# Down projection of tiles 1 to 7 by seven block products in place of eight

### What does this kernel compute?

```python
def reference(x, W_qkv, W_out, w_gate, w_up, w_down):   # x: 16 x 2048 x 1024
    # windowed attention: 16 heads of 64, windows of 128, one window back, rotary q and k
    x = layernorm(x + attention(x, W_qkv) @ W_out)
    wg, wu, wd = (w * (1 / 127) for w in (w_gate, w_up, w_down))  # int32, 3072 hidden
    h = silu(x @ wg.T) * (x @ wu.T)                               # 3072 columns
    return layernorm(x + h @ wd.T)                                # 1024 columns
```

### What does the change do?

For a pair of windows (w, w + 2), the hidden chunks 0 to 11 and 12 to 23, and the two halves of the output columns, the down projection is a product of 2 x 2 blocks. The change does it with seven block products of 12 matmuls where there were eight, from sums and differences of blocks on either side; 14 products make a tile. Products accumulate upon each other in a bank (only products 2, 6 and 7 start a bank anew), and each running sum is taken to one block of the output with a sign. ScalarE copies it to SBUF (`take`), VectorE adds it to the row (`add`); for the last tile VectorE adds from PSUM. The forms of `h` are made by VectorE in the gate stage (`sum_h`, the first `form_1` and `form_6`) and in the attention stage. Four forms of the weights replace `wd` in place during the gate stage of tile 1, three more are kept in DRAM as bf16 and come in through the `gu` buffers as five products' worth of three loads of 512 KB in each attention stage from tile 2 on (`stream`); for the last tile they are loaded in its gate stage. Tile 0 keeps its eight products.

```diff
+SEQ = [(2, 0), (6, 0), (1, 0), (5, 0), (3, 0), (4, 0), (7, 0), (7, 1), (6, 1), (1, 1), (2, 1), (3, 1), (5, 1), (4, 1)]
+TAIL = [(6, 0), (2, 0), (1, 0), (5, 0), (3, 0), (7, 0), (4, 0), (7, 1), (6, 1), (2, 1), (1, 1), (5, 1), (3, 1), (4, 1)]
+NK = NT - 1
+KC = HC // 2
+TARGET = {1: (1, 1, -1), 2: (0, 1, -1), 3: (0, 1, 1), 4: (0, 0, 1), 5: (1, 1, 1), 6: (1, 0, -1), 7: (1, 0, 1)}
+FORMS_NEEDED = {(6, 0): 4, (1, 0): 4, (3, 0): 5, (1, 1): 6, (6, 1): 7, (3, 1): 8}
+STREAM = [(6, 0), (3, 0), (7, 1), (6, 1), (3, 1)]
+STREAMED = {(6, 0): 0, (3, 0): 1, (7, 0): 2, (7, 1): 2, (6, 1): 3, (3, 1): 4}
+SCRATCH = {6: 0, 3: 1, 7: 2}
+ROWS = [0, 2, 3, 1]
...
+def product_bank(k, i):
+    m, pair = order_of(k)[i]
+    if k == NK - 1:
+        return 7 if m in (2, 5, 7) or (m, pair) == (4, 1) else 6
+    return 7 if m in (2, 5) or (m, pair) == (7, 0) else 6
...
+        def h_form(k, m, pair):
+            if m == 2:
+                return h4[:, 0:KC, pair, :]
+            if m == 4:
+                return h4[:, KC:HC, pair, :]
+            if m == 7:
+                return h4[:, KC:HC, pair + 2, :]
+            if m == 5:
+                return h4[:, 0:KC, pair + 2, :]
+            if pair == 1:
+                return {1: h4[:, 0:KC, 0, :], 6: h4[:, 0:KC, 2, :], 3: h4[:, KC:HC, 0, :]}[m]
+            if m == 3:
+                return by_chunk(yfb[:, 0:1536])
+            if k == NK - 1:
+                return by_chunk(turnb[:, 0:1536] if m == 6 else turnb[:, 2048:3584])
+            return by_chunk(x16b[:, 0:1536] if m == 6 else x16b[:, 1536:3072])
...
+        part_buf = [turn.ap().bitcast(F32)[:, 1024 + 512 * i:1536 + 512 * i] for i in range(2)]
...
+            def product(k, i, c0=0, c1=KC):
+                m, pair = order_of(k)[i]
+                t, tail, n = k + 2, k == NK - 1, 14 * k
+                streamed = STREAMED.get((m, pair))
+                if c0 == 0:
+                    if (m, pair) in FORMS_NEEDED:
+                        e.wait_ge(G["hform"], 8 * k + FORMS_NEEDED[m, pair])
+                    if m == 5:
+                        e.wait_ge(G["hsum"], KC * (k + 1))
+                    if k == 0 and i == 0:
+                        e.wait_ge(G["wform"], 24)
+                    if tail:
+                        if i >= 2:
+                            e.wait_ge(G["m_ad"], n + i - 1)
+                        if m in (6, 3):
+                            e.wait_ge(G[f"tail{m}"], 48)
+                    elif i in (6, 7):
+                        e.wait_ge(G["r1"], 8 * t + i - 5)
+                    elif i == 10:
+                        e.wait_ge(G["r1"], 8 * t + 4)
+                    elif i >= 2:
+                        e.wait_ge(G["m_cp"], n + {2: 2, 3: 1, 4: 3, 5: 5, 8: 8, 9: 9, 11: 10, 12: 11, 13: 12}[i])
+                for c in range(c0, c1):
+                    if streamed is None:
+                        x, half = {1: (c, 0), 2: (c, 1), 4: (KC + c, 0), 5: (KC + c, 1)}[m]
+                        rhs = wd3[:, x, 512 * half:512 * half + 512]
+                    elif tail and m != 7:
+                        rhs = tail_home[m][:, 512 * c:512 * c + 512]
+                    else:
+                        r = stream_slot(t, c // 4 if tail else 3 * streamed + c // 4)
+                        if c % 4 == 0:
+                            e.wait_ge(gu_ld[r % 3], 16 * (r // 3 - 3))
+                        rhs = gu[r % 3][:, 512 * (c % 4):512 * (c % 4) + 512]
+                    mm = e.matmul(out=bank(product_bank(k, i)), lhsT=h_form(k, m, pair)[:, c, :], rhs=rhs,
+                                  start=(c == 0 and m in (2, 6, 7)), stop=(c == KC - 1), skip_group_check=True)
+                    if c in (3, 7) and streamed is not None and not tail and (m, pair) != (7, 0):
+                        mm.then_inc(G["used"], 1)
+                if c1 == KC:
+                    mm.then_inc(G["m_mm"], 1)
...
+                    if t > 1:
+                        k = t - 2
+                        if p == 0:
+                            product(k, 0)
+                        scores(t, 2 * p + 1)
+                        if p == 0:
+                            product(k, 1)
+                        elif p == 1:
+                            product(k, 2)
+                            product(k, 3, 0, 6)
+                        elif p == 2:
+                            product(k, 3, 6, KC)
+                            product(k, 4)
+                        elif p == 3:
+                            product(k, 5)
+                            outp(t, 0)
+                        elif p == 4:
+                            product(k, 6)
+                            product(k, 7)
+                        elif p == 5:
+                            product(k, 8)
+                            outp(t, 1, (0,))
+                            product(k, 9)
+                            outp(t, 1, (1,))
+                        elif p == 6:
+                            product(k, 10)
+                            product(k, 11)
+                        elif t < NT - 1:
+                            product(k, 12)
+                            product(k, 13)
+                            outp(t, 2)
+                        else:
+                            product(k, 12)
+                            outp(t, 2)
+                        continue
...
+            def take(k, i):
+                n = 14 * k + i
+                e.wait_ge(G["m_mm"], n + 1)
+                if i >= 2:
+                    e.wait_ge(G["m_ad"], n - 1)
+                e.copy(out=part_buf[i % 2], in_=bank(product_bank(k, i))).then_inc(G["m_cp"], 1)
...
+            def sum_h(t, hc):
+                e.wait_ge(G["h"], 24 * t + hc + 1)
+                e.tensor_tensor(out=h_sb[:, hc * TILE + 256:(hc + 1) * TILE],
+                                in0=h_sb[:, hc * TILE + 256:(hc + 1) * TILE],
+                                in1=h_sb[:, hc * TILE:hc * TILE + 256], op=ALU.add).then_inc(G["hsum"], 1)
+            def form_1(k, pair, nth, c0=0, c1=KC):
+                if c0 == 0 and pair == 0 and k < NK - 1:
+                    e.wait_ge(G["v_mm"], 8 * (k + 3))
+                if pair == 1:
+                    e.wait_ge(G["m_mm"], 14 * k + order_of(k).index((2, 0)) + 1)
+                    e.wait_ge(G["hform"], 8 * k + nth - 1)
+                e.wait_ge(G["hsum"], KC * k + c1)
+                e.tensor_tensor(out=h_form(k, 1, pair)[:, c0:c1, :], in0=h4[:, c0:c1, pair + 2, :],
+                                in1=h4[:, KC + c0:KC + c1, pair + 2, :], op=ALU.subtract).then_inc(G["hform"], 1)
...
+            def form_6(k, pair, nth, c0=0, c1=KC):
+                if pair == 1:
+                    e.wait_ge(G["m_mm"], 14 * k + order_of(k).index((5, 0)) + 1)
+                e.wait_ge(G["hform"], 8 * k + nth - 1)
+                e.tensor_tensor(out=h_form(k, 6, pair)[:, c0:c1, :], in0=h4[:, c0:c1, pair, :],
+                                in1=h_form(k, 1, pair)[:, c0:c1, :], op=ALU.subtract).then_inc(G["hform"], 1)
...
+            def form_w(n):
+                c, step = 2 * (n // 4), n % 4
+                w11, w12 = wd3[:, c:c + 2, 0:512], wd3[:, c:c + 2, 512:1024]
+                w21, w22 = wd3[:, KC + c:KC + c + 2, 0:512], wd3[:, KC + c:KC + c + 2, 512:1024]
+                if n == 0:
+                    e.wait_ge(G["form_st"], 16 * 9)
+                if step == 0:
+                    e.tensor_tensor(out=w21, in0=w21, in1=w22, op=ALU.subtract).then_inc(G["wform"], 1)
+                elif step == 1:
+                    e.tensor_tensor(out=w12, in0=w11, in1=w12, op=ALU.subtract).then_inc(G["wform"], 1)
+                elif step == 2:
+                    e.wait_ge(G["wform"], n)
+                    e.tensor_tensor(out=w11, in0=w11, in1=w22, op=ALU.add).then_inc(G["wform"], 1)
+                else:
+                    e.wait_ge(G["wform"], n)
+                    e.tensor_tensor(out=w22, in0=w11, in1=w12, op=ALU.subtract).then_inc(G["wform"], 1)
...
+            def add(k, i):
+                m, pair = order_of(k)[i]
+                part, half, sign = TARGET[m]
+                w, tail, n = pair + 2 * part, k == NK - 1, 14 * k + i
+                row, hs = row_buf(k, w), slice(half * 512, (half + 1) * 512)
+                among = same_target(k, i)
+                if not tail and (m, pair) in ((2, 0), (6, 0), (7, 1)):
+                    e.wait_ge(row_st(w), {0: 32 + 32 * k, 2: 16 * k, 3: 32 + 16 * k}[w])
+                if tail and (m, pair) in ((2, 0), (7, 1)):
+                    e.wait_ge(row_st(w), 32 + 32 * k if w == 0 else 32 + 16 * k)
+                e.wait_ge(G["m_mm"] if tail else G["m_cp"], n + 1)
+                if among[0] < i:
+                    e.wait_ge(G["m_ad"], 14 * k + among[0] + 1)
+                kept = w == 1 and not tail
+                if kept:
+                    e.wait_ge(G["y1"], k + 1)
+                e.scalar_tensor_tensor(out=row[:, hs], in0=bank(product_bank(k, i)) if tail else part_buf[i % 2],
```

(180 more changed lines are left out.)

377 lines of the change are left out of this document (282 added, 95 removed).

### What does the profiler show before the change?

How to read it: one execution, slowest core, us unless ns; L and a number is a source line. 1 busy time by engine, 2 the same in 40 slices (tenths; PEclk the granted TensorE clock), 3 DMA queues, 4 the chain that set the end, 5 groups by cost and what they waited for, 6 DMA issues and landing times.

```text
span 1556.0 us, 24118 instructions; the slowest of 8 cores (1551.5 to 1556.0 us)
## 1 busy us (share of the span) xinstructions
PE 1524.3 (98%) x8888; PEld 725.9 (47%) x8888; DVE 623.9 (40%) x1041; ACT 462.8 (30%) x679; POOL 213.5 (14%) x398
## 2 busy tenths in 40 slices
PE   6899999999999999999999999999999999999998
PEld 2444445444454444544445444454445444455444
DVE  0663127423364323632247322572326623266213
ACT  1542233322333223332233322433224322233110
POOL 7002120011101111011110121101111011100100
PEclk9999999999999999999999999999999999999999
DMA  9998985498856989379883898748987489783911
GB/s 150 203 195 157 159 128 111 87 174 155 141 97 97 173 154 142 79 123 167 151 136 70 144 172 143 122 90 136 173 142 129 86 140 170 123 143 80 166 26 55
DMA packets 126531, 205.68 MB, mean 132 GB/s; under 512 B 56528, under 2 KB 64848, under 8 KB 126416
## 3 DMA queue, kind: packets, MB, share of 16 engines
q0 software_dynamic: 62624, 157.31, 64.4%
q1 hardware_dynamic: 63792, 46.82, 11.9%
HBM read 316.81 MB, written 16.78 MB: 214 GB/s over the span
## 4 chain that ended last, share of the span: by engine, by line
PE 95%; DMA 2%; ACT 1%; DVE 1%; issue 0%; POOL 0%; SPq 0%; DVEq 0%; ACTq 0%; POOLq 0%
PE sc L536 42%; PE dn L421 21%; PE dn L490 7%; PE dn L334 5%; PE pvb L334 5%; PE dn L341 3%; PE pvb L341 2%; PE sc L334 2%; PE sc L382 2%; PE pvb L401 2%; DMA wv<-wv_d 1%; DMA gu<-wgu_d 1%; PE sc L341 1%; DMA rotb<-qraw 0%; ACT wd L666 0%
## 5 line engine op out<-in xcount | busy, mean ns | idle before, releaser
L536 PE MATMUL sc<-y_fm,gu 128*128 128x512 bf16 (+1 forms) x2656 | 585.8, 376 | 1.9 <-DMA gu<-wgu_d 1.5
L536 PEld LDWEIGHTS sc<-y_fm,gu 128*128 128x128 bf16 x2656 | 258.5, 98 | 310.4 <-issue 2.8
L901 DVE TENSOR_TENSOR h_sb<-pt,sc 128x512 bf16<-128x512 bf16 x190 | 130.6, 688 | 622.3 <-PE sc L536 590.0
L421 PE MATMUL dn<-wd,h_sb 128*128 128x512 bf16 x1512 | 337.7, 379 | 0.0
L701 ACT ACTIVATE pt<-sc,consts 128x512 bf16<-128x512 f32 x190 | 130.6, 688 | 321.2 <-PE sc L536 321.1
L421 PEld LDWEIGHTS dn<-wd,h_sb 128*128 128x128 bf16 x1512 | 142.6, 98 | 169.7
L666 ACT ACTIVATE pt<-sc,consts 128x1024 f16<-128x1024 f32 x112 | 129.7, 1201 | 214.9 <-PE sc L382 214.9
L1044 POOL DMA_DIRECT2D gu<-wgu_d x165 | 87.7, 531 | 612.0 <-PE sc L536 571.9
L490 PE MATMUL dn<-wo,attn_fm 128*128 128x512 f16 x496 | 112.1, 379 | 0.0
L862 DVE SCALAR_TENSOR_TENSOR r<-dn,consts,y_tm 128x512 f32<-128x512 f32 x62 | 46.6, 751 | 107.7 <-PE dn L421 107.7
L805 DVE TENSOR_TENSOR pt<-pt,mask 128x1024 f16<-128x1024 f16 x112 | 74.6, 686 | 22.8 <-ACT pt L666 21.3
(11 more groups left out here) (167 smaller groups left out, 1160.4 us busy)
## 6 DMA issues: line engine op xcount, KB each, us to landing
gu<-wgu_d POOLq DMA_DIRECT2D x165, 512.0 KB, 6.8
qk<-wqk_d POOLq DMA_DIRECT2D x96, 256.0 KB, 7.4
out_tm<-r SPq DMA_DIRECT2D x31, 512.0 KB, 3.5
rotb<-qraw SPq DMA_DIRECT2D x224, 64.0 KB, 5.6
xt<-x_tm POOLq DMA_DIRECT2D x30, 256.0 KB, 6.1
x<-x_fm POOLq DMA_DIRECT2D x14, 512.0 KB, 13.0
wd<-wgu_d POOLq DMA_DIRECT2D x12, 512.0 KB, 70.3
wd<-wd_d POOLq DMA_DIRECT2D x24, 256.0 KB, 10.8
```

Of the source, the lines that this page charges most:

```text
L421: mm = e.matmul(out=bank(D_BANK[p]), lhsT=h_sb[:, hc * TILE + w * 128:hc * TILE + (w + 1) * 128], rhs=wd[:, hc * 1024 + half * 512:hc * 10 ...
L536: mm = e.matmul(out=bank(b0 + part)[:, w0 * 128:w1 * 128], lhsT=wt[:, part * 1024 + dc * 128:part * 1024 + (dc + 1) * 128], rhs=y_fm[:, dc ...
L901: e.tensor_tensor(out=h_sb[:, hc * TILE:(hc + 1) * TILE], in0=a_sb[hc % 2], in1=bank(gu_bank(t, hc) + 1), op=ALU.mult).then_inc(G["h"], 1)
```

### What were the times without the change?

| what | value |
| --- | --- |
| median of three runs | 1560.21 us |
| profiled execution, span of its slowest core | 1556.0 us (cores: 1551.5 to 1556.0 us) |
| TensorE matmul busy | 1524.3 us, 98% |
| VectorE busy | 623.9 us, 40% |
| ScalarE busy | 462.8 us, 30% |
| share of TensorE in the chain that ended last | 95% |
| granted TensorE clock, mean of each core | 0.997 or 0.998 |
| DMA queue q0, share of 16 engines' span | 64.4% |
| DMA queue q1, share of 16 engines' span | 11.9% |
| HBM read / written | 316.81 MB / 16.78 MB |

### Did it help?

Change in run time: +6.4%.

The changed kernel took 1656.43, 1661.0 and 1663.51 us. Against the kernel before, the ratio is 1.0641, with a 95% interval of 1.0618 to 1.0664: some 100 us slower, where a gain of 18 us had been forecast. (A fourth run of each, 1751.9 us of the changed kernel and 1654.99 us of the one before, was in the slower state that some executions of any kernel here show, and is left out.) The profiled execution took 1654.6 us.

What follows compares the result with a forecast made beforehand. TensorE was taken to bound the kernel everywhere after the start: 1560 us less 36 us of matmuls gives 1524, and about 18 us lost to new waits gives 1542 us, with a range of 1528 to 1564 us.

Steps and rivals of the forecast that it cites:

- The saving: Down projection, tiles 1 to 7: 24 of 192 matmuls a tile fall away, 168 x 0.213 = 36 us in all.
- VectorE at 85 to 90 per cent and waits for running sums: Attention stage: near 10 us more VectorE work fills it to 85 to 90 per cent; TensorE waits for running-sum copies.
- The wait for the first form, about 1 us a tile: After the last gate chunk, the first form stands between VectorE and the second product, about 1 us a tile.
- The streamed loads: Attention stage: 15 loads of 512 KB a tile on queues 42.9 and 21.3 per cent taken; part of 18 us lost.
- The rival, 1584 us: Six tiles: loads take 6.5 us, five streamed products wait about 2 us each, 10 us a tile; 1584 us; slower 0.18.

### Why was the prediction wrong?

**The main cause.** The seven-product form needs three weight blocks that this kernel does not keep on the chip, and fetches them again in every attention stage: 15 loads of 512 KB, 7.5 MB, in a stage whose DMA queues were already 64% taken. With all the copies, adds and forms kept but each of those loads cut to 16 KB that nothing reads, the kernel took 1.0094 times the time before instead of 1.0641. So the streamed loads cost about 5.5%, some 85 us. The traces show two large parts of it. TensorE waited 46.5 to 60.1 us by core for the loads, 58.2 us on core 4. And its matmuls ran at a lower clock behind those gaps: the same 8,708 matmuls kept it busy 1520.7 to 1529.7 us, and 1498.7 to 1505.0 us with the small loads, some 22 us. A third loss, 15.4 to 33.1 us of waiting for the transposed attention, came with the change but is for the most part not the stream's: with the small loads 15.0 to 22.1 us of it stayed. It belongs to the input loads, below.

**The saving: right in the count, and most of it seen in the stages.** 24 matmuls fewer a tile were to save 5.1 us each, 36 us in all. With the stream as good as away and the input loads placed later, stages of 77.5 us (76.6 in one) came down to 73.2 to 75.1 us on core 2, 2.4 to 4.3 us each; the tail after the last gate chunk fell from 41.5 to 38.2 us.

**VectorE at 85 to 90 per cent and waits for running sums: too high, and another wait.** This was given as the first cost. With the stream as good as away, in a stage of 73.5 us, VectorE was busy for 54.75 us, 74%. Of the 10 us more that were forecast some 7 came (47.93 us in the stage before, on another core). Over that whole stage VectorE had been busy 47.93 of 76.60 us, 63%; the 20 us that the prediction read, with 15.36 us, 77%, were a fuller part of such a stage. For a running sum TensorE waited less than 1 us at a time, a few times in the whole kernel. But VectorE's order did cost: with the loads out of the way, 0.5 to 1.7 us a stage before the second half of an output projection, 7.4 us in six stages. In the changed kernel this does not show, because the waits for DMA are longer.

**The wait for the first form, about 1 us a tile: too high.** In the changed kernel 1.2 us stood before the first product once, in tile 2, for the last weight form, and 1.8 us before the tail for its first form.

**The streamed loads: the step that failed.** The prediction saw that they come on top of queues taken to 42.9 and 21.3 per cent, and that some have little more than 4 us from the release of a buffer to its use, and then gave 2 to 3 us a tile to all new waits together. It had not set the landing time against that gap: a gate load took 6.5 us to land in that stretch, more than 4. In the changed kernel the gap before the ninth of the 14 products was 2.8 us in every stage of the slowest core, and TensorE waited 2.7 to 4.3 us at its end. The loads of one stage landed 9.2 us after issue in the median, and the waits for them came to 9.7 us a tile (58.2 over six, on core 4). Cut to a quarter of the bytes, the loads landed in 5.1 us in the median and still left 34.7 us of waits, so the gap is too short even for smaller loads. The Trainium skill, DMA: Bandwidth & Descriptors, section Anatomy of one DMA, gives about 2.0 us fixed and the bytes at 436 GB/s on top, which makes an estimate of 3.2 us for 512 KB. The shortest landing here, 3.5 us, is near it; the median of 8.3 us in the whole run is 5 us above it.

**The rival, 1584 us: the loads priced rightly, two terms left out.** It priced 10 us a tile of waits for loads, and 9.7 were measured. It left out the clock, some 32 to 40 us in all (TensorE's busy time hardly moved where 36 us of matmuls had gone), and the wait for the transposed attention, 15.4 to 33.1 us by core. The prediction named no transfer that the loads could hold up. That the stream alone can hold the transposes up was seen with the full loads made but no product waiting for them: the time was 1.0752, and 123.2 us of waits for the transposed attention stood on the slowest core, where before there had been none. The Trainium skill, Trainium Kernel Development and Optimization, section Key Constraints, says that transfers issued from different queues run on the same 16 DMA engines and interleave. The traces agree: the loads are issued on GpSimd's queue and the transposes on SyncE's, and the median landing of the transposes went from 4.0 us before to 9.9 us in that run.

**Not priced at all: what the buffers that the forms use push aside.** The forms live in the input buffer, so the next tile's input loads start in the middle of the stage, when the first window's attention is being turned. With small unread loads, 2.1 to 3.4 us of wait stood there in each stage of the slowest core; with the input loads started later it went in tiles 2 to 6, and the kernel came from 1.0094 to 0.9968. In the changed kernel itself the same move gave 1.0504 in place of 1.0641. That even 0.9968 is not the full saving of 2.3% has four parts on core 2: the last stage, 72.1 us where 60.3 was to be had (67 to 76 us by core); 9.2 us in the stages of tiles 2 to 6, nearly all of it waits for VectorE; a slower stage of tile 1, 81.2 us against 77.5 (77.5 to 81.2 by core), in which the weight forms are stored in DRAM; and 1.8 us in the tail. In the last stage gate loads stand beside the transposes; how much of the loss each of them and the stores of the weight forms has was not tried.

### What carries over to other kernels?

An exchange of matmuls for traffic is priced in the stage where the traffic runs: the bytes added against what the DMA engines have left there, and for each load the time from the release of its buffer to its use against the landing time of loads in that very stretch, not of a free queue. Then look for what else uses the DMA engines there, such as short transposes that stand in a chain, and for which other loads the new buffers push into their time: here taking away the wait for the loads only moved the cost to the transposes. Gaps of a few microseconds cost more than themselves when the clock falls behind them (here 87 to 97 us of idle time came with some 32 to 40 us of slower matmuls), so a stage without a gap is worth more than its idle time.

### What did the runs show of the hardware?

- After gaps of 3.3 and 3.7 us in one stage of the changed kernel TensorE ran at its lower level, 1.2 in place of 2.4 GHz: the granted clock was 0.50 from 458 to 462 us, and four matmuls of 512 columns took 1.87 us. In the kernel before, with no gap in the stage, it never left 1.00 there. Three stretches of that stage, from between the gaps, the second gap and behind it:

```profile
446.00:450.00 4.00, 4.00 (x21) 1.79 (x19) 2.91 (x5) 2.58 (x6) 1.05 (x2) 1.00 0.17 37
454.00:458.00 4.00, 1.58 (x5) 0.46 (x6) 3.17 (x6) 0.00 (x0) 0.59 (x1) 0.69 1.06 365
458.00:462.00 4.00, 3.31 (x9) 0.97 (x8) 0.00 (x0) 0.00 (x0) 0.53 (x1) 0.50 1.08 197
```

- Transposes of a normed row of 256 KB, which took 3.8 us in the median before, took 13.7 us in the changed kernel, and 8.8 us with its streamed loads cut to 16 KB and unread, where the first gate loads are still issued beside them (all on the slowest cores).
